# Attention sums of layer two written out for all tiles, with norms, record visits and scatters moved into other stages

**Profile.** How to read it: one execution, slowest core, us unless ns; L and a number is a source line. 1 busy time by engine, 2 the same in 40 slices (tenths; PEclk the granted TensorE clock), 3 DMA queues, 4 the chain that set the end, 5 groups by cost and what they waited for, 6 DMA issues and landing times. The chain is left out here.

```text
span 5215.6 us, 71651 instructions
## 1 busy us (share of the span) xinstructions
PE 3494.7 (67%) x19586; PEld 2858.9 (55%) x19586; DVE 2674.5 (51%) x6352; ACT 1453.0 (28%) x3128; POOL 3038.8 (58%) x3068
## 2 busy tenths in 40 slices
PE   1796477624888788037788764444549657999879
PEld 1664466514777655037777763333425435777758
DVE  4562477665666255556664454343400143656567
ACT  0012232202444301024444002222201112666513
POOL 0002677776777577777776646777367601777720
PEclk9998788856999799569998665555579868999979
DMA  3022000014777443137776223212123111333310
GB/s 108 23 67 62 2 9 11 10 49 113 211 211 212 115 127 94 24 106 212 211 211 153 86 78 96 53 52 54 48 87 98 51 50 57 105 105 105 105 47 26
DMA packets 300114, 475.04 MB, mean 91 GB/s; under 512 B 131672, under 2 KB 180652, under 8 KB 299096
## 3 DMA queue, kind: packets, MB, share of 16 engines
q0 software_dynamic: 151008, 319.22, 22.8%
q1 hardware_dynamic: 132614, 132.53, 8.7%
q10 hardware_dynamic: 16130, 19.20, 1.2%
HBM read 406.68 MB, written 65.16 MB: 90 GB/s over the span
## 5 line engine op out<-in xcount | busy, mean ns | idle before, releaser
L1100 PE MATMUL a_sums<-a_mask,a_x 128*128 128x128 f32 x7488 | 1081.5, 300 | 575.7 <-issue 368.8
L1050 POOL DMA_INDIRECT a_x<-table,row_src x1248 | 1184.1, 949 | 481.8 <-issue 298.8
L1100 PEld LDWEIGHTS a_sums<-a_mask,a_x 128*128 128x128 f32 x7488 | 970.4, 208 | 687.1 <-issue 398.5
L694 POOL DMA_INDIRECT gn_ex<-k_tab,row_src x800 | 773.8, 967 | 282.1 <-issue 246.5
L1064 DVE SCALAR_TENSOR_TENSOR a_mask<-a_iota,rel,gn_ex 128x512 f32<-128x512 f32 (+1 forms) x1248 | 708.4, 610 | 0.8 <-issue 0.7
L1113 ACT COPY gn_h_t<-a_sums 128x508 f32 x832 | 485.9, 584 | 647.7 <-PE a_sums L1100 647.6
L958 POOL DMA_INDIRECT a_x<-support,la_s_row x464 | 445.3, 960 | 165.4 <-issue 140.4
L593 POOL DMA_INDIRECT s_rec<-mo_late_rec,mo_late_at x240 | 236.8, 987 | 147.2 <-issue 72.2
L1075 DVE TENSOR_TENSOR gn_h_t<-gn_h_t,a_sums 128x4 f32 x832 | 134.1, 161 | 355.1 <-ACT gn_h_t L1113 343.9
L689 POOL DMA_INDIRECT q_at<-gn_q_node,gn_start_row x25 | 30.0, 1200 | 483.5 <-issue 483.5
L1010 PE MATMUL a_sums<-a_x,a_mask 128*125 128x256 f32 x928 | 262.3, 408 | 63.4 <-DMA a_x<-support,la_s_row 51.2
(11 more groups left out here) (592 smaller groups left out, 6065.4 us busy)
## 6 DMA issues: line engine op xcount, KB each, us to landing
p_kl_lo<-lo_rows SPq DMA_DIRECT2D x112, 250.0 KB
a_x<-table,row_src POOLq DMA_INDIRECT x1248, 3.7
moe_w<-in_L_ffn_w SPq DMA_DIRECT2D x16, 1024.0 KB
gn_ex<-k_tab,row_src POOLq DMA_INDIRECT x800, 2.9
table<-g1t_rows SPq DMA_DIRECT2D x50, 250.0 KB
table<-p_out ACTq DMA_DIRECT2D x50, 250.0 KB
a_x<-support,la_s_row POOLq DMA_INDIRECT x464, 2.8
h_old<-gn_h_t SPq DMA_DIRECT2D x1, 6250.0 KB, 20.2
```

The source lines that it names most:

```text
L694: pool.indirect_dma_start(S.k_edge[:, c, 0:self.H], None, self.k_tab, bass.IndirectOffsetOnAxis(ap=S.row_src[:, c:c + 1], axis=0)).then_in ...
L1050: pool.indirect_dma_start(x[v % BODY][:, u, :], None, table, bass.IndirectOffsetOnAxis(ap=S.row_src[:, c:c + 1], axis=0)).then_inc(landed[ ...
L1100: last = pe.matmul(sums[:, c % SUMS, h * P:(h + 1) * P], x[v % BODY][:, u, h * HID:(h + 1) * HID], mask[v % MASKS][:, u, h, :], start=True ...
```

**Old kernel.**

| what | value |
|---|---|
| time, median of 3 runs | 5222.14 us (5221.46 to 5227.05) |
| the profiled execution | 5217.36 us, span 5215.6 us |
| PE (TensorE matmul) busy | 3494.7 us, 67% |
| POOL (GpSimd) busy | 3038.8 us, 58% |
| DVE (VectorE) busy | 2674.5 us, 51% |
| ACT (ScalarE) busy | 1453.0 us, 28% |
| mean granted TensorE clock | 0.817 of full |

**Reference program.**

```python
E = 53125 edges (sorted by dst), N = 3125 nodes, D = 256, float32
xn = _layernorm(x)
x  = x + gnn0(xn) + mix0(xn)          # gnn0: 3 layers of attention over edges; mix0: dense
x  = x + moe(_layernorm(x))           # 8 experts, capacity, scatter and gather of rows
xn = _layernorm(x)
x  = x + segment_sum(w_e * (xn @ weight)[src], dst) + bias   # weighted sums over edges
       + linear_attention_block(xn)   # q, k, v with phi(k) = where(k > 0, k + 1, exp(k))
x  = x + token_feed_forward(_layernorm(x))
# linear attention needs, over all nodes:
kv    = einsum("blhd,blhe->bhde", phi(xn @ Wk + bk), xn @ Wv + bv)
k_sum = phi(xn @ Wk + bk).sum(axis=1)
```

**Change tried.** Seven pieces change together.

- `edges`: 16 loads of first and last destinations, one element per descriptor, go; the same rows come from eight matmuls against the identity.
- The four norms are computed in the stage before (`RowNorm`), tile by tile as rows are made.
- `gnn_first`: the products of W with q and k are put in the middle of the row counts on TensorE, their copies go to ScalarE, and the 25 scatters of q rows, which ran at the head of `mix0`, run there as tiles are finished.
- Key gathers ahead of the first half of `mix0` go from 96 to 112 chunks, in the second half from 320 to 304.
- Record scatters: 60, 60 and 24 chunks in the three softmaxes (88, 88 and 0 before), 272 in the experts' stages (240 before: 40, then 25 per expert; now 40, then 29 per expert).
- `attention_sums`: written out for 25 tiles in five staggered steps, two `kv` and `sup` buffers in PSUM, three of the features; one matmul of 512 columns for k and v; VectorE adds the biases.
- The work of `bucket_visits` is done in pieces between the tiles of `attention_sums`.

```diff
-EARLY_RECS = 176
-EARLY_KEYS = 96
+RECS_AT = (0, 60, 120, 144)
+EARLY_RECS = RECS_AT[-1]
+EARLY_KEYS = 112
...
-                for h in range(2 * HEADS):
-                    sp.dma_start(rows_i[h:h + 1, 0, 0:CH], S.dst_pad[1:EP + 1].rearrange(
...
-                dve.wait_ge(loaded, 16 * (6 + 4 * HEADS))
+                dve.wait_ge(loaded, 16 * 6)
...
+                for n, j in enumerate((0, P - 1)):
+                    for k in range(KB):
+                        last = pe.matmul(turn[0:2 * HEADS, n, k * CK:(k + 1) * CK],
+                                         f["dst"][:, k, j:j + 1].broadcast_to([CK, 2 * HEADS]), S.ident[0:CK, 0:CK],
+                                         start=True, stop=True)
...
+class RowNorm:
+    def moments(self, dve, t):
+        dve.bn_stats(self.stats[:, t, :], self.S.x[:, t, :]).then_inc(self.measured, 1)
+    def finish(self, dve):
...
-            keys = KeyGather(S, b, HEADS, k_tab, q_at, range(NT), range(EARLY_KEYS))
+            keys = KeyGather(S, b, HEADS, k_tab, q_at, range(0), range(EARLY_KEYS))
...
+                    starts.tensor(pe, range(MIDDLE))
+                    pe.wait_ge(w_loaded, 96)
+                    for c in range(6):
...
+                    starts.tensor(pe, range(MIDDLE, starts.LAST + 5))
...
-                             records=((layer - 1) * EARLY_RECS // 2, layer * EARLY_RECS // 2))
+                             records=RECS_AT[layer - 1:layer + 1])
...
-        edge_softmax(nc, S, "s3_", S.q_at3, 1)
+        edge_softmax(nc, S, "s3_", S.q_at3, 1, records=RECS_AT[2:4])
...
+        def steps(*phases):
+
+            for n in range(NT + 4):
+                for behind, phase in phases:
+                    if 0 <= n - behind < NT:
+                        phase(n - behind)
...
+                steps((0, norm), (3, feature), (2, halves), (0, lambda t: visits.vector(dve, t)))
...
+                steps((0, copy), (2, power), (1, support))
...
-                        last = pe.matmul(kv_ps[:, n, 0:D], S.ones[0:1, 0:TP], bkv[:, n * D:(n + 1) * D],
-                                         start=False, stop=True)
+                    for c in range(2):
+                        last = pe.matmul(kv_ps[:, s, :], xt[s][:, c, :], wkv[:, c].rearrange("p n d -> p (n d)"),
+                                         start=(c == 0), stop=(c == 1))
...
-                pipeline(pe, (0, turn), (1, project), (2, add_up))
+                steps((0, turn), (1, project), (4, add_up), (0, lambda t: visits.tensor(pe, t)))
...
-        bucket_visits(nc, a, S)
```

More of the change, by code:

```diff
@@ L270, in edges, with _ @@
         with nc.Block() as block:
+            @block.scalar
+            def _(act):
+                norm.root(nc, act)
             @block.sync
@@ L345, in _ @@
                 st(dve.tensor_scalar(S.pen_last[:], w["t1"][:], -BIG, None, ALU.mult))
+                dve.wait_ge(firsts_mm, 1)
+                for n in range(2):
+                    st(dve.tensor_copy(rows_f[:, n, 0:CH], turn[0:2 * HEADS, n, 0:CH]))
                 st(dve.memset(eq[:], 0.0))
@@ L369, in _ @@
                 dve.memset(tmp[:], 0.0).then_inc(turned, 1)
+                dve.wait_ge(S.x_loaded, 16)
+                for t in range(NT):
+                    norm.moments(dve, t)
+                norm.finish(dve)
                 dve.wait_ge(turned, 2)
@@ L420, in vector, with tensor @@
             self.vector_part(dve, n)
-    def tensor(self, pe):
-        for n in range(self.LAST + 5):
+    def tensor(self, pe, parts):
+        for n in parts:
             self.tensor_part(pe, n)
@@ L599, in finish @@
             pool.wait_ge(self.scattered[n], self.count[n])
-def bucket_visits(nc, a, S):
+class BucketVisits:
     V, VC, QB = PAIR_VISITS, PAIR_VISITS * PAIR, PAIRS // CK
[L607 to L674, removed]
@@ new lines, in __init__ @@
+    def __init__(self, S, a, b):
+        V, VC, QB = self.V, self.VC, self.QB
+        self.S = S
+        S.s_tile = a.sb("s_tile", [1, V], I32)
+        S.s_row = a.sb("s_row", [P, VC], I32)
+        S.s_rel, S.s_ew = a.sb("s_rel", [P, VC]), a.sb("s_ew", [P, VC])
+        self.iota_i, self.iota = b.sb("bv_iota_i", [P, V], I32), b.sb("bv_iota", [P, V])
+        self.rec = b.sb("bv_rec", [CK, KB, P, REC])
+        self.ge, self.limit = b.sb("bv_ge", [CK, QB, NT - 1]), b.sb("bv_limit", [CK, QB])
+        self.end, self.before = b.sb("bv_end", [CK, QB]), b.sb("bv_before", [CK, QB, V])
+        self.pair, self.tile_at = b.sb("bv_pair", [P, V]), b.sb("bv_tile_at", [P, V])
+        self.pick = b.sb("bv_pick", [CK, KB, VC])
+        self.ps = b.ps("bv_ps", [P, 512])
+        self.loaded, self.step, self.counted_from, self.compared, self.counted, self.picked, self.expanded, self.taken = (
+            b.sem("bv_" + n) for n in ("loaded", "step", "counted_from", "compared", "counted", "picked", "expanded", "taken"))
@@ new lines, in load, with gpsimd, vector @@
+    def load(self, sp):
+        sp.dma_start(self.rec[:], self.S.s_rec.rearrange("(k c j) f -> c k j f", k=KB, c=CK)).then_inc(self.loaded, 16)
+    def gpsimd(self, pool):
+        pool.iota(self.iota_i[:], pattern=[[1, self.V]], base=0, channel_multiplier=0).then_inc(self.counted_from, 1)
+    def vector(self, dve, n):
+        S, V, VC, QB = self.S, self.V, self.VC, self.QB
+        if n == 2:
+            self.st = st = Steps(dve, self.step)
+            dve.wait_ge(self.counted_from, 1)
+            st(dve.tensor_copy(self.iota[:], self.iota_i[:]))
+            for q in range(QB):
+                st(dve.tensor_scalar(self.limit[:, q:q + 1], S.part_col[0:CK], float(PAIR * P),
+                                     float(PAIR * P * (q * CK + 1) - 1), ALU.mult, ALU.add))
+            for q in range(QB):
+                st(dve.tensor_scalar(self.ge[:, q, :], S.bucket_end[0:CK, 0:NT - 1], self.limit[:, q:q + 1], None, ALU.is_le))
+            st(dve.tensor_reduce(self.end[:], self.ge[:], AX.X, ALU.add))
+            for q in range(QB):
+                st(dve.scalar_tensor_tensor(self.end[:, q:q + 1], S.part_col[0:CK], float(q * CK), self.end[:, q:q + 1],
+                                            ALU.add, ALU.add))
+            for q in range(QB):
+                dve.tensor_scalar(self.before[:, q, :], self.iota[0:CK], self.end[:, q:q + 1], None,
+                                  ALU.is_gt).then_inc(self.compared, 1)
+        if n == 5:
+            st = self.st
+            dve.wait_ge(self.counted, 1)
+            st(dve.tensor_copy(self.pair[:], self.ps[:, 0:V]))
+            st(dve.tensor_tensor(self.tile_at[:], self.iota[:], self.pair[:], ALU.subtract))
+            st(dve.tensor_copy(S.s_tile[:], self.tile_at[0:1, :]))
+            for u in range(PAIR):
+                for k in range(KB):
+                    st(dve.tensor_scalar(self.pick[:, k, u::PAIR], self.pair[0:CK, :], float(PAIR), float(u - k * CK),
+                                         ALU.mult, ALU.add))
+        if n == 6:
+            dve.tensor_scalar(self.pick[:], self.pick[:], S.part_col[0:CK, 0:1], None, ALU.is_equal).then_inc(self.picked, 1)
+        if n == 9:
+            dve.wait_ge(self.expanded, 1)
+            dve.tensor_copy(S.s_row[:], self.ps[:, 0:VC]).then_inc(self.taken, 1)
+        if n == 12:
+            dve.wait_ge(self.expanded, 2)
+            at = self.tile_at[:].unsqueeze(2).broadcast_to([P, V, PAIR])
+            dve.scalar_tensor_tensor(S.s_rel[:].rearrange("p (v u) -> p v u", u=PAIR), at, float(-TP),
+                                     self.ps[:, 0:VC].rearrange("p (v u) -> p v u", u=PAIR), ALU.mult,
+                                     ALU.add).then_inc(self.taken, 1)
+        if n == 15:
+            dve.wait_ge(self.expanded, 3)
+            dve.tensor_copy(S.s_ew[:], self.ps[:, 0:VC])
@@ new lines, in tensor @@
+    def tensor(self, pe, n):
+        if n == 4:
+            pe.wait_ge(self.compared, self.QB)
+            for q in range(self.QB):
+                last = pe.matmul(self.ps[:, 0:self.V], self.S.ones[0:CK, :], self.before[:, q, :], start=(q == 0),
+                                 stop=(q == self.QB - 1))
+            last.then_inc(self.counted, 1)
+        if n in (8, 11, 14):
+            f = (n - 8) // 3
+            if f:
+                pe.wait_ge(self.taken, f)
+            else:
+                pe.wait_ge(self.loaded, 16)
+                pe.wait_ge(self.picked, 1)
+            for k in range(KB):
+                last = pe.matmul(self.ps[:, 0:self.VC], self.rec[:, k, :, f], self.pick[:, k, :], start=(k == 0),
+                                 stop=(k == KB - 1))
+            last.then_inc(self.expanded, 1)
@@ L943, in source_sums @@
         mix.prepare(a)
+        norm, made = RowNorm(S, a), a.sem("made")
         with nc.Block() as block:
@@ L990, in _ @@
                 dve.wait_ge(added, V)
-                for g in range(NT // PART):
+                for g in range(NT // PART + 1):
                     at = slice(g * PART, (g + 1) * PART)
```

(127 more changed lines are left out.)

209 lines of the change are left out of this document (96 added, 113 removed).

**Effect.** The edit saved 3.1% of the run time.

The changed kernel takes 5063.85 us (median of 4 runs, 5051.31 to 5064.86) against 5223.38 us before beside it, so 160 us less; the ratio of the means is 0.9688, 95% interval 0.9671 to 0.9705. The profiled execution is the shortest of the four (5051.31 us, span 5049.5 us); the other three took 5063 to 5065 us. The traces differ by 5215.6 - 5049.5 = 166 us.

What follows compares the result with a forecast made beforehand. The prediction took the kernel as a chain of stages, each bounded by the engine or transfer that ends it; its terms, 37 + 62 - 1 - 25 + 52 + 16 + 5 = 146 us less, gave 5076 us, range 5040 to 5115 us.

Steps and rivals of the forecast that it cites:

- Attention sums and visits: Attention loop and the visits behind it: TensorE bounds the loop, and 52 us go.
- The bias matmuls: Attention loop: two pairs of about 0.62 us a tile on TensorE, 31 us in 25 tiles, go.
- The waits: Attention loop: double buffers remove most of the 21 us that TensorE waits.
- The visits: Behind the attention sums: the 24 us stage and its barrier go, its matmuls stay on TensorE, some 10 us.
- Softmaxes: First two softmaxes: with 28 scatters fewer VectorE ends them, about 31 us less twice; the third loses 1 us.
- Experts: Experts' stage: four more scatters per expert cost 5.1 us, POOL becomes the limit, stage ends about 25 us later.
- First stage: Start of the kernel: VectorE no longer waits behind element-wise loads, about 25 us less if raw loads land near 30 us.
- norms: Four norm stages lose their barriers and some idle time, about 12 us.
- weights: Weights stage of the first layer: gains about 8 us.
- q scatters: Scatters behind the tiles of the first layer's weights stage: lose 3 us.
- Beside `mix0`: POOL's list gets shorter, so ScalarE ends the first half: about 12 us less, and 4 in the second half.
- The feared outcome: Whole kernel: experts' stage 25 us longer, softmaxes and attention sums gain nothing, only norms' 12 us gained: 5235 us; slower 0.02.

**Why the prediction was right, and which terms were mis-sized.**

The kernel fell from 5223.38 to 5063.85 us; 5076 us was forecast, with a range of 5040 to 5115 us. The main cause is in two places, and both are a matter of which engine ends a stage: the attention sums with the visits, where TensorE lost matmuls and waits (66 us), and the softmaxes of the first two edge layers, where POOL's scatters no longer end the stage (61.5 us).

**Attention sums and visits: right cause, mis-sized.** The forecast was that TensorE bounds this loop and that 52 us go: 31 for the bias matmuls, most of 21 us of waiting (6.6 of them ahead of the loop, which buffers can't remove), and a visits stage of 24 us less 10 us of its matmuls. These parts add up to as much as 66 us; the forecast gave no working for taking 52. In the traces the stretch fell from 185.3 to 119.1 us, 66 us, and with the old loop and the separate visits put back the kernel took 5123.52 us, 70 us more than the estimate of 5053.5 us for the changed kernel beside it. The 66 us are 64 in the loop (152.2 us before, 88.5 us in the new form without the visits), 9 in the visits, less 7 that the stage now waits longer for loads at its head. In the loop a tile went from 5.70 us in the mean to 3.24, which is 61 of the 64 us:

- The bias matmuls took 2 x 0.62 us a tile, 31 us, as forecast. The rows show some 10 us more: the products beside them took 0.95, 1.06 and 0.96 us, where products of the same size take 0.86 each in the new loop. The forecast had no term for this. With one-row matmuls put back into the new loop, once in a tile, each tile was 1.25 us longer and the loop 26.5 us (kernel 5087.91 us, 34 us more).
- The waits went too, some 20 us: from the start of a tile's sums to the next tile's first matmul 1.20 us passed in the mean before, 0.45 now. In the old loop TensorE waited there for VectorE's normalized tile. The forecast put this down to the buffers; with one buffer put back into the new order, TensorE waited 0.80 us in most tiles and the loop was 16.0 us longer (kernel 5071.54 us, 17 us more, an interval that just overlaps). What the new order of steps gives without the second buffer was not run alone.
- The single product of 512 columns for k and v saves nothing that the rows show: it takes 1.72 us, twice the 0.86 of one of 256 columns.

**The visits** were forecast to lose their 24 us stage and to keep some 10 us on TensorE. As a stage behind the new loop they took 26.9 us from the loop's end to the next stage's start. In pieces their matmuls take 10.7 us, as forecast, but they lengthen the loop by 14.2 us: VectorE does its part of the visits ahead of a normalized tile, TensorE waits 2.14 us for that, and its next product takes 3.55 us instead of 1.88 at a granted clock of 0.55. This wait had no term. With 3.4 us still left at the end of the loop and a wait for loads at its head that is 2.1 us longer, the spread is worth 7 us.

**Softmaxes: right.** VectorE was done 34 us before the first softmax's next stage; POOL's last scatters ended it. The forecast was 31 us twice; the traces have 30.0 and 31.5 us. With 88, 88 and 0 scatters put back the softmaxes were 31.7 and 31.0 us longer. Now VectorE ends them, 2.7 us before the next stage. Still fewer scatters would bring nothing by this path: POOL's last issue ends at 1122.6 us, and with the 11.7 us that lay between such an end and the next stage before the change, an estimate of POOL's own end is 1134.3 us, against 1141.8 us for the next stage.

**Experts: right.** POOL waited 1.86 us for an output, and four more scatters of 1.28 us were forecast to make it the limit, at 25 us. An expert now takes 38.15 us instead of 34.9 in the mean, and the stage 23.9 us more; with the old split of the scatters the stage fell by 24.1 us and the whole kernel took 5096.31 us, 43 us more. So moving scatters is a trade: 61.5 us gained, 24 us paid here and 2 in the third softmax.

**First stage, norms, weights, q scatters: right within some 2 us each.** VectorE starts 24.0 us earlier (25 forecast), now behind the raw loads; the norms give 9.9 us (12), the weights stage 9.9 (8), the q scatters cost 4.3 (3). These pieces were read from the two traces and not undone one by one.

**Beside `mix0`: the first half right, the second mis-sized.** The first half lost 11.7 us (12 forecast). For the second, 4 us were forecast and the trace has 14.0. The step that failed is this size. The forecast gave no working for it and named only the length of POOL's list, not the tails behind the two engines. The next stage starts 14.0 us after the end of POOL's last issue where that gather ends the half, and 5.5 us after ScalarE's last copy where that does. Before the change POOL's last issue ended only 1.2 us behind ScalarE's copy, but the tails make that 9.6 us. The other 4.4 us are ScalarE's copy, which ended 407.2 us after the start of the half instead of 411.6; that is luck as far as is known, for with the same code it ended after 417.8 us in another run, whose half took 423.3 us. With 16 gathers put back there the half took 426.97 us, as before (426.74). The whole-kernel times (5062.97 against 5054.9 us, overlapping intervals) don't settle the size.

**The sum.** The terms made 146 us; the traces differ by 166 us and the medians by 159.5 us. The excess over the forecast is the stretch of attention sums and visits (14 us) and the second half beside `mix0` (10 us), less small losses. The profiled execution of the changed kernel is 12.5 us shorter than its median, that of the kernel before 6.0 us; hence the 6.5 us by which the traces show more than the medians. The feared outcome, moved scatters that cost the experts 24 us while softmaxes and attention gain nothing, didn't come: only its cost did.

**What to carry to other kernels.**

Ask of each stage which engine's last instruction ends it and how far behind the next engine is: that gap, not the busy share, bounds what moved work can bring, and work that is moved should go where its engine waits (here 1.86 us an expert of room for 5.1 us of scatters, 24 us paid). In a loop that TensorE fills, count its matmuls from start to start: whatever is cut or added there is time, so that a bias of one row belongs on a VectorE that has room, and a separate stage folded into the loop still costs its matmuls, and waits where its steps stand ahead of the loop's own on another engine. Add the tail behind the last transfer when two engines compete to end a stage.

**What the runs showed of the hardware.**

- **Same code, other clock.** The second half beside `mix0` took 412.6 to 412.8 us in the changed kernel and in four of its variants with this code, and 423.3 us in the variant with one `kv` buffer, which differs only far behind it. Windows of its 100 us from 600 us, first the changed kernel, then that variant:

```profile
600.00:700.00 100.00, 64.91 (x411) 57.21 (x412) 70.67 (x105) 30.34 (x70) 75.84 (x78) 0.90 0.09 9
```

```profile
600.00:700.00 100.00, 67.89 (x390) 60.10 (x390) 63.58 (x98) 28.73 (x64) 76.18 (x77) 0.83 0.08 9
```

  The mean granted clock is 0.90 against 0.83, both between the two levels (1.2 and 2.4 GHz), and 5% fewer matmuls fit in. A difference of 10 us between two traces is therefore not yet one of the code.
- **Matmuls of one row are no cheaper.** With one-row matmuls put back into the changed loop, four with one row and 256 columns took 1.05 us from start to start, and the four with 128 rows and 256 columns behind them 0.96 us, against 0.86 us without them. The Trainium skill says so in "TensorE: Matmul & The Clock Gate", section "Why this matters for your kernels": a single matmul of 32 rows takes as long as one of 128. The trace agrees, down to one row.
- **Scatters beside VectorE.** POOL's issue of a scatter took 0.98 us at the median in the experts' stage (at most 1.20 of 272) and up to 4.76 us in the first softmax, where the issues of 60 took 88 us in all. The one of 4.76 us began during a VectorE operation on two tiles that ended at 1050.93 us, and itself ended 0.87 us behind it, at 1051.80; the last scatter (1120.61 us) ended 0.85 us behind the operation of 104x2048 beside it. Beside one that reads one of its two tiles from PSUM (`s_rows_ps`) the issue took 0.98 us (timeline of the changed kernel):

```profile
1046.51 4.42 DVE L816 TENSOR_TENSOR s_q_all<-s_q_all,s_q_rows 104x4096 f32<-104x4096 f32 x1
1047.04 4.76 POOL L605 DMA_INDIRECT s_rec<-s_rec,s_rec_at  x1 [0.30 <-issue]
...
1058.29 2.29 DVE L826 TENSOR_TENSOR s_rowed<-s_rows_ps,s_q_all 104x2048 f32<-104x2048 f32 x1
1059.41 0.98 POOL L605 DMA_INDIRECT s_rec<-s_rec,s_rec_at  x1 [0.30 <-issue]
```

  The Trainium skill, "SBUF — State Buffer", section "SBUF: two separate sides", tells of a port pair that VectorE and GpSimd share: an operation of VectorE with two inputs in SBUF and one of GpSimd that reads SBUF exclude each other, and the second waits until the first ends. These rows agree with that; no run here isolates it.
- **A longer wait at the head of the attention stage.** From the stage's start to the first matmul 13.1 us pass, against 6.2 before; in the run with the visits as a stage of their own, which doesn't load their records here, it is 10.95 us. The loads of the biases, now spread over 125 rows, may be the rest; that was not tried.
